# Wide scatter matmuls in three of four edge passes of a graph network: 128 moving columns for 64

## The chip, the cores and the metric

The kernel runs on one core of one Trainium2 chip. The metric is device time of one execution in microseconds; the executions of the kernel before took 5016.37, 5021.48 and 4996.88 us, median 5016.37 us. TensorE is called PE here, its weight loads PEld; VectorE is DVE, ScalarE is ACT, GpSimd is POOL, and the queue that only issues DMAs and moves semaphores is SP.

## The reference

50,000 nodes with 64 features (D = 64) and 50,000 edges `(src, dst)`; the nodes pass four graph layers, each followed by a residual sum and a layer norm. What matters here is that every layer sums per-edge rows into nodes:

```python
out = jax.ops.segment_sum(msgs, row, num_segments=n)          # layer 0, by source
out = jax.ops.segment_sum(transformed, dst, num_segments=n)   # layer 1, xw[r, src] by destination
agg = jax.ops.segment_sum(e, row, num_segments=h.shape[0])    # layer 2, edge MLP, by source
h   = relu(gcn_conv(x, src, dst, W1, b1, n))                  # layer 3, twice a sum by destination
out = gcn_conv(h, src, dst, W2, b2, n) + (x @ W_emb + b_emb)
```

All arithmetic is float32 in the sums.

## The kernel before

The kernel first sorts the edges by source ("S") and by destination ("D") on the chip. A sorted list is 392 tiles of 128 edges. The nodes are 392 buckets of 128 nodes, eight buckets to a bank (`BL = 8`), 49 banks. `stair_pass` is one pass over a sorted list that gathers a row per edge and adds it into its node's bucket. It is called four times: `e0` (list S, with the sort of D beside it), `e1` (list D, layer 1), `e3` and `e4` (list D, the two convolutions of layer 3). The layer 2 pass is another function, `mlp_pass`.

Within a pass the engines work on 784 steps, 16 to a group (`GS = 16`), 49 groups:

- POOL (L1020 to L1028) issues one indirect DMA for each of the 392 tiles, which gathers 128 rows of 64 floats into `msgs`, a ring of `HELD = 128` tiles. It waits for room in that ring, and for the gather eight before.
- SP (L1056 to L1064) waits for each gather's landing in order and counts `s_ready` up.
- DVE (L1137 to L1148) builds, per group, sixteen 128x128 one-hot matrices in one instruction (L1140): it compares the numbers 0 to 127 with the keys of the group's edges. The numbers come from `nodes`, a copy in PSUM of the first 128 columns of the SBUF constant `iota` (L1116). Then it waits until the group's tiles have landed and the banks it needs are ready, and gives the group free (`s_go`).
- PE (L1263 to L1278) does one matmul per step: a one-hot matrix as weights, 64 columns of `msgs` moving, added into a bucket of `ring`, four PSUM banks. Tile and bucket come from registers that are loaded from `order["table"]`. A float32 matmul appears in the trace as two weight loads and two matmuls, so a group has 32 of each.
- ACT (L1397 to L1408) copies a finished bank out (`bank_out`; in `e3` and `e4` scaled, eight instructions) and fills the ring's slot with the start of bank m + 4 (`begin_bank`).

A pass begins with four blank matmuls of 512 columns on the ring (L1241), after which ACT fills it with the starting rows. `e1` ends in a layer norm with transposes on PE (`normed`), `e3` and `e4` in a 64x64 product per node, two nodes per 128 columns (`conv`); these parts begin when all 49 groups are done.

PSUM has eight banks of 512 float32 columns; a pass uses four for `ring`, one for `nodes`, three for `spare` (transposes and small products).

Of the kernel before, what the change touches and what calls it, by code (L numbers as in the profile page):

```python
# [16 lines left out]
P = 128  # L17
N = 50000
D = 64
# [230 lines left out]
class Sorter:  # L250
# [190 lines left out]
    def dve_table(self, dve):  # L441
# [23 lines left out]
        if "halves" in order:  # L465
# [29 lines left out]
                                               ALU.logical_shift_left))  # L495
        self.step(dve, nc.vector.tensor_scalar(self.within[:, :], self.within[:, :], 22, None,
                                               ALU.logical_shift_left))
# [349 lines left out]
def stair_pass(nc, label, K, order, column, source, sums, fresh=None, sort=None, extra=None, turned=None,  # L847
               start=None, scale=None, rows=None, normed=None, conv=None, finish=None):

# [6 lines left out]
    with ExitStack() as ctx:  # L856
# [381 lines left out]
        def _(pe):  # L1238
            pe.wait_ge(s_blank, 1)
            for r in range(RING):  # L1240
                mm = nc.tensor.matmul(ring[:, r * 512:(r + 1) * 512], blank[:, 0:P], blank[:, :], start=True, stop=True)  # L1241
            if begins:
                mm.then_inc(s_begun, 1)
            if fresh is not None:
                pe.wait_ge(s_code, 1)
                for c in range(QUAD):
                    mm = flip128(nc, spare[0][0:PART, c * P:(c + 1) * P], code[:, c * PART:(c + 1) * PART],
                                 K["ident"][:, :])
                mm.then_inc(s_pcode, 1)
                pe.wait_ge(s_codet, 1)  # L1250
                pe.wait_ge(s_chosen, QUAD)
                for half in range(2):
                    for c in range(QUAD):
                        mm = nc.tensor.matmul(spare[1 + half][:, 0:T], codet[:, c, :],
                                              chosen[:, c, half * T:(half + 1) * T], start=c == 0, stop=c == QUAD - 1)
                    mm.then_inc(s_pkeys, 1)
            if extra is not None:
                pe.wait_ge(s_list, 16)
                for c in range(QUAD):
                    mm = flip128(nc, spare[0][0:PART, c * P:(c + 1) * P],  # L1260
                                 entry.bitcast(F32)[:, c * PART:(c + 1) * PART, 3], K["ident"][:, :])
                mm.then_inc(s_pextra, 1)
            for g in range(GROUPS):  # L1263
                _, at = nc.values_load_multi_w_load_instructions(
                    order["table"][0:1, g * GS:(g + 1) * GS], [mybir.EngineType.PE], min_val=0,
                    max_val=((RING * BL - 1) * D << 16) + (HELD - 1) * D,
                    skip_runtime_bounds_check_because="both parts are masked to their rings before they are stored")
                pe.wait_ge(s_go, g + 1)
                for k in range(GS):
                    tile = nc.s_assert_within(  # L1270
                        at[k] & 0xffff, 0, (HELD - 1) * D,
                        skip_runtime_bounds_check_because="the tile is masked to the ring before it is stored")
                    bucket = nc.s_assert_within(
                        at[k] >> 16, 0, (RING * BL - 1) * D,
                        skip_runtime_bounds_check_because="the bucket is masked to the ring before it is stored")
# [16 lines left out]
            if conv is not None:  # L1292
# [34 lines left out]
            if normed is not None:  # L1327
                for c in range(CHUNKS):
# [12 lines left out]

        @block.scalar
        def _(act):
# [19 lines left out]
            def bank_out(m):  # L1363
                r = m % RING
                if rows is not None:
                    held = rows[:, m * 512:(m + 1) * 512]
                else:
                    held = stage[r][:, :]
                if scale is None:
                    nc.scalar.copy(held, ring[:, r * 512:(r + 1) * 512]).then_inc(s_stage, BL)  # L1370
                    return
                for k in range(BL):
                    at = (r * BL + k) * D
                    nc.scalar.activation(held[:, k * D:(k + 1) * D], ring[:, at:at + D], ACT.Identity,  # L1374
                                         scale=scale[:, m * BL + k:m * BL + k + 1]).then_inc(s_stage, 1)

            if not begins:
                act.wait_ge(s_blank, 1)
                act.sem_inc(s_free, RING)
            else:  # L1380
# [16 lines left out]
            for m in range(BANKS):  # L1397
# [6 lines left out]
                act.wait_ge(s_stage, BL * (m + 1))  # L1404
                if not begins:
                    nc.scalar.copy(ring[:, r * 512:(r + 1) * 512], blank[:, :]).then_inc(s_free, 1)
# [1200 lines left out]
def gnn(nc, x, src, dst, rel, ew, W, eW1, eb1, eW2, eb2, nW1, nb1, nW2, nb2, W1, b1, W2, b2, We, be, out):  # L2607
# [20 lines left out]
    with ExitStack() as ctx:  # L2628
# [85 lines left out]
        for order in orders.values():  # L2714
# [4 lines left out]
                 for n, key, payload in (("S", "src", ("dst", "src", "ew")), ("D", "dst", ("src", "rel", None)))}  # L2719
# [5 lines left out]
        rows = holding.enter_context(nc.sbuf_tensor("rows", [P, T * D], F32))[:, :]  # L2725
        stair_pass(nc, "e1", K, orders["D"], 2, xw, None, fresh=listing["D"], start=x1, rows=rows, normed=(x2, x2t))
        mlp_pass(nc, K, orders["S"], rows, x2, x2s, keyrows, ews, messages, sums2,
# [6 lines left out]
        stair_pass(nc, "e3", K, orders["D"], 0, y3, None, start=y3, scale=K["dinv"], rows=rows,  # L2734
                   conv=([w1], spread["1"][:, :], y4))
        stair_pass(nc, "e4", K, orders["D"], 0, y4, None, scale=K["dinv"], rows=rows,
                   conv=([w2, wemb], spread["2"][:, :], None), finish=(x3, out))

# [24 lines left out]
```

## Time and profile before

| | before |
|---|---|
| profiled execution, its time | 5016.37 us |
| its span in the trace | 5014.6 us |
| median of three executions | 5016.37 us |
| mean granted TensorE clock | 0.677 |
| busy: PE, PEld, DVE, ACT, POOL | 3620.0, 2963.1, 2133.0, 1329.9, 2935.3 us |
| `e1` gathers, first start to last start | 1804.5 to 2295.6 us |
| `e3` gathers | 3790.2 to 4278.3 us |
| `e4` gathers | 4366.5 to 4854.6 us |

The profile lists busy time for each engine, the idle time before each group of instructions with what ended it, and the clock that the throttle granted to TensorE as a share of 2.4 GHz (0.50 is 1.2 GHz). An engine that is busy for 70% of a stretch need not bound it: which wait ends last decides, and that is read from the timeline of the stretch. Times of instructions are microseconds from the span's start, and L numbers are lines of the kernel.

### The profile page before, as it was taken

What the parts mean: (1) busy time and instruction counts of PE and PEld (TensorE: products, weight loads), DVE (VectorE), ACT (ScalarE), POOL (GpSimd) and SP (SyncE); (2) the same over time, 40 slices, a digit from 0 to 9 for tenths busy, and PEclk for the clock granted to TensorE, in tenths of its full rate; (3) what the DMA queues carried; (4) which work ended last, traced back from release to release, by engine and by line L of the source; (5) the groups of instructions that cost most, each with busy time, mean ns of one, the idle gap of its engine ahead of it and who ended that gap; (6) DMA issues with size and microseconds to landing.
All of it is one profiled execution on the core that took longest, in us unless ns stands there. A gap on an engine that the chain in (4) does not pass through costs nothing. (4 is left out here: it accounts for less than half of the span.)

```text
span 5014.6 us, 72142 instructions
## 1 busy us (share of the span) xinstructions
PE 3620.0 (72%) x19787; PEld 2963.1 (59%) x19787; DVE 2133.0 (43%) x4838; ACT 1329.9 (27%) x2839; POOL 2935.3 (59%) x2834
## 2 busy tenths in 40 slices
PE   4665457675878246775898889888995777867778
PEld 3331157664333036674798656776774667767678
DVE  8999833435898012223211112432552222522225
ACT  1110001111565101113111345443441222222225
POOL 1777867775778767774677730000116777277753
PEclk9776655555898655555555799999995555755559
DMA  3003211112888331113655655554654111311115
GB/s 128 3 3 104 93 47 52 50 51 76 318 334 314 118 126 27 27 27 145 194 151 148 181 180 180 189 177 170 234 202 152 27 27 27 120 27 27 27 37 181
DMA packets 311482, 589.49 MB, mean 118 GB/s; under 512 B 178785, under 2 KB 180702, under 8 KB 292960
## 3 DMA queue, kind: packets, MB, share of 16 engines
q1 hardware_dynamic: 146819, 465.93, 25.9%
q0 software_dynamic: 87808, 66.01, 6.4%
q10 hardware_dynamic: 76506, 53.12, 3.2%
q8 instruction: 191, 3.13, 0.3%
q14 instruction: 158, 1.29, 0.1%
HBM read 286.68 MB, written 310.95 MB: 119 GB/s over the span
## 5 line engine op out<-in xcount | busy, mean ns | idle before, releaser
L1276 PE MATMUL e_ring<-e_msgs,e_hot 128*128 x6272 | 1387.4, 422 | 584.0 <-DVEq L1148 584.0
L1276 PEld LDWEIGHTS e_ring<-e_msgs,e_hot 128*128 128x128 f32 x6272 | 1351.9, 331 | 621.2 <-issue 621.2
L1025 POOL DMA_INDIRECT e_msgs<-y,index_D x784 | 739.8, 944 | 341.1 <-issue 219.7
L1140 DVE TENSOR_TENSOR e_hot<-e_nodes,keys_D 128x2048 f32<-128x2048 f32 x147 | 336.9, 2292 | 1105.6 <-SPq L1064 1062.6
L603 POOL DMA_INDIRECT list_S<-s_place,s_target x392 | 427.4, 1090 | 212.9 <-issue 118.6
L603 POOL DMA_INDIRECT list_D<-d_place,d_target x392 | 452.6, 1155 | 160.6 <-issue 118.0
L2410 POOL TENSOR_TENSOR n_sq<-n_cent 128x1792 f32<-128x1792 f32 x14 | 44.4, 3172 | 790.4 <-DVE n_cent L2305 790.4
L1584 POOL DMA_INDIRECT m_far<-x,index_S x392 | 403.1, 1028 | 133.9 <-issue 109.1
L1025 POOL DMA_INDIRECT e_msgs<-y,index_S x392 | 397.0, 1013 | 135.4 <-issue 110.3
L1025 POOL DMA_INDIRECT e_msgs<-x_by_relation,index_D x392 | 372.9, 951 | 134.4 <-issue 110.0
L1374 ACT ACTIVATE rows_late<-e_ring,dinv 128x64 f32<-128x64 f32 x784 | 170.9, 329 | 757.7 <-PE e_ring L1276 757.7
L817 PE MATMUL s_p_deg<-s_hot_low,s_hot_high 128*128 128x392 f16 x784 | 234.6, 440 | 182.3 <-DVE s_hot_low L714 180.5
L1734 PE MATMUL m_ring<-rows,m_hot 128*128 x1568 | 338.4, 419 | 23.6 <-DVEq L1681 21.6
L1734 PEld LDWEIGHTS m_ring<-rows,m_hot 128*128 128x128 f32 x1568 | 334.7, 329 | 27.8 <-issue 26.7
L2069 PE MATMUL d_p_w<-wall,d_xt 64*128 64x512 f32 x784 | 227.1, 701 | 75.3 <-DVE d_stage L2028 73.2
L1791 PE MATMUL m_ring<-rows,m_hot 128*128 x1568 | 227.7, 303 | 59.4 <-issue 52.1
L1791 PEld LDWEIGHTS m_ring<-rows,m_hot 128*128 128x128 f32 x1568 | 214.6, 190 | 72.5 <-issue 68.5
L817 PEld LDWEIGHTS s_p_deg<-s_hot_low,s_hot_high 128*128 128x128 f16 x784 | 74.3, 116 | 299.5 <-DVE s_hot_low L714 246.5
L2096 ACT COPY d_stage<-d_p_w 128x512 f32<-128x512 f32 x294 | 160.8, 589 | 164.1 <-PE d_p_w L2069 159.3
L1140 DVE TENSOR_TENSOR e_hot<-e_nodes,keys_S 128x2048 f32<-128x2048 f32 x49 | 112.1, 2287 | 213.7 <-SPq L1064 213.6
L1241 PE MATMUL e_ring<-e_blank 128*128 128x512 f32 x32 | 24.9, 950 | 232.8 <-DVE e_blank L1115 232.8
L1687 DVE TENSOR_TENSOR rows<-m_p,be 128x512 f32<-128x512 f32 x98 | 67.8, 692 | 286.8 <-PE m_p L1761 284.8
(394 smaller groups left out, 5514.0 us busy)
## 6 DMA issues: line engine op xcount, KB each, us to landing
x_by_relation<-d_stage SPq DMA_DIRECT2D x98, 1024.0 KB
m_keyrow<-keys_by_step SPq DMA_DIRECT2D x49, 512.0 KB, 5.2
rows<-pairs_by_edge SPq DMA_DIRECT2D x49, 512.0 KB, 4.0
messages<-rows SPq DMA_DIRECT2D x98, 256.0 KB, 2.1
rows<-messages SPq DMA_DIRECT2D x49, 512.0 KB, 3.9
sums<-m_stage ACTq DMA_DIRECT2D x98, 256.0 KB, 2.3
n_in<-sums SPq DMA_DIRECT2D x14, 1792.0 KB, 8.2
s_xc<-x_padded SPq DMA_DIRECT2D x28, 448.0 KB, 3.8
```

Source lines behind the costliest of these rows:

```text
L603: pool.indirect_dma_start(out=self.listing, out_offset=bass.IndirectOffsetOnAxis(ap=self.target[:, t:t + 1], axis=0), in_=self.place[:, t, ...
L817: mm = nc.tensor.matmul(p_deg[m // QUADS][:, 0:T], hot_high[m % 2][:, j, :], hot_low[m % 2][:, j, :], start=q == 0 and j == 0, stop=q == Q ...
L1025: pool.indirect_dma_start(out=msgs[:, (i % HELD) * D:(i % HELD + 1) * D], out_offset=None, in_=source, in_offset=bass.IndirectOffsetOnAxis ...
L1140: nc.vector.tensor_tensor(hot[g % 2][:, :, :], bc(nodes[:, 0:P].unsqueeze(1), [P, GS, P]), bc(order["keys"][:, g * GS:(g + 1) * GS].unsque ...
L1276: mm = nc.tensor.matmul(ring[:, bass.ds(bucket, D)], hot[g % 2][:, k, :], msgs[:, bass.ds(tile, D)], start=False, stop=False, skip_group_c ...
L1374: nc.scalar.activation(held[:, k * D:(k + 1) * D], ring[:, at:at + D], ACT.Identity, scale=scale[:, m * BL + k:m * BL + k + 1]).then_inc(s ...
L1584: pool.indirect_dma_start(out=far[:, (i % AHEAD) * D:(i % AHEAD + 1) * D], out_offset=None, in_=source, in_offset=bass.IndirectOffsetOnAxi ...
L1687: nc.vector.tensor_tensor(biased[q % 2].rearrange("p (t f) -> p t f", f=HID), p_2[:, :, :], bc(weights["b2"][:, :].unsqueeze(1), [P, QUAD, ...
L1734: mm = nc.tensor.matmul(ring[:, bass.ds(tile, D)], hot[g % HOTS][:, k, :], region[:, bass.ds(bucket, D)], start=False, stop=False, skip_gr ...
L1791: mm = nc.tensor.matmul(ring[:, bass.ds(bucket, HID)], hot[g % HOTS][:, k, :], msgs[:, bass.ds(tile, HID)], start=False, stop=False, skip_ ...
L2069: nc.tensor.matmul(p_w[m % NW][:, :], xt[w % 2][half:half + D, k // 2, :], wall[half:half + D, :], start=True, stop=True).then_inc(s_pw, 1)
L2096: nc.scalar.copy(stage[w % 3][:, k, :], p_w[m % NW][:, :]).then_inc(s_ea, 1)
```

## The change

`stair_pass` gets a flag `wide`, set for `e1`, `e3` and `e4`.

With it each step's matmul moves 128 columns: the 64 columns of the tile twice, by a broadcast view. A bucket then takes 128 columns of PSUM, of which the second 64 are a copy that nothing reads. The ring is still 32 buckets and so takes all eight banks. `nodes` is no longer a copy in PSUM but the SBUF constant itself, and `spare` lies in banks 5 to 7 of the ring. The blank matmuls cover eight banks, four at first and four once `spare` has been used. ACT copies each bank of 512 values in two halves, by views that skip the unused 64 columns, and raises `s_free` once both are in. The table of D holds bucket offsets that are twice as large.

```diff
@@ stair_pass, buffers
-        ring = ps("ring", [P, RING * 512])
-        nodes = ps("nodes", [P, 512])
-        spare = [ps(f"spare{n}", [P, 512]) for n in range(3)]
+        if wide:
+            ring = ps("ring", [P, 2 * RING * 512])
+            nodes = K["iota"]
+            spare = [ring[:, n * 512:(n + 1) * 512] for n in range(5, 8)]
+            s_half = sem("half")
+        else:
...
+        step = 2 * D if wide else D
@@ DVE
-            nc.vector.tensor_copy(nodes[:, 0:P], K["iota"][:, 0:P]).then_inc(s_nodes, 1)
+            if wide:
+                dve.sem_inc(s_nodes, 1)
+            else:
+                nc.vector.tensor_copy(nodes[:, 0:P], K["iota"][:, 0:P]).then_inc(s_nodes, 1)
@@ PE, before the groups
-            if begins:
+            if begins and not wide:
                 mm.then_inc(s_begun, 1)
...
+            if wide:
+                if fresh is not None:
+                    pe.wait_ge(s_keys, 2)
+                for r in range(RING, 2 * RING):
+                    mm = nc.tensor.matmul(ring[:, r * 512:(r + 1) * 512], blank[:, 0:P], blank[:, :],
+                                          start=True, stop=True)
+                if begins:
+                    mm.then_inc(s_begun, 1)
@@ PE, a step
-                    mm = nc.tensor.matmul(ring[:, bass.ds(bucket, D)], hot[g % 2][:, k, :], msgs[:, bass.ds(tile, D)],
-                                          start=False, stop=False, skip_group_check=True)
+                    moved = msgs[:, bass.ds(tile, D)]
+                    if wide:
+                        moved = bc(moved.unsqueeze(1), [P, 2, D])
+                    mm = nc.tensor.matmul(ring[:, bass.ds(bucket, step)], hot[g % 2][:, k, :],
+                                          moved, start=False, stop=False, skip_group_check=True)
@@ ACT
+            def kept(r, h):
+                return ring[:, (2 * r + h) * 512:(2 * r + h + 1) * 512].rearrange("p (t f) -> p t f", f=2 * D)[:, :, 0:D]
+
+            def refill(r, of, s_done):
+                for h in range(2):
+                    nc.scalar.copy(kept(r, h), of[:, h * 256:(h + 1) * 256].rearrange("p (t f) -> p t f", f=D)
+                                   ).then_inc(s_half, 1)
+                halves[0] += 2
+                act.wait_ge(s_half, halves[0])
+                act.sem_inc(s_done, 1)
...
+                if wide and scale is None:
+                    for h in range(2):
+                        nc.scalar.copy(held[:, h * 256:(h + 1) * 256].rearrange("p (t f) -> p t f", f=D), kept(r, h)
+                                       ).then_inc(s_stage, BL // 2)
+                    return
```

The start of `e1` on DVE, before. `keys_D` are the edges' keys, `e_hot` the one-hot matrices; both lie in SBUF, `e_nodes` lies in PSUM:

```order
L1115 MEMSET e_blank 128x512
L1116 COPY e_nodes<-iota 128x128
L1118 TENSOR_TENSOR rows<-iota,keys_D 98x784
L1122 TENSOR_SCALAR rows<-rows,slots 98x784 x4
L1126 COPY index_D<-rows 128x392 x2
L1128 CAST rows<-rows 128x392
L1132 SCALAR_TENSOR_TENSOR keys_D<-keys_D,e_spare 128x392 x2
L1140 TENSOR_TENSOR e_hot<-e_nodes,keys_D 128x2048
L1143 TENSOR_LOAD gates_D
```

The same place in the changed kernel:

```order
L1122 MEMSET e_blank 128x512
L1128 TENSOR_TENSOR rows<-iota,keys_D 98x784
L1132 TENSOR_SCALAR rows<-rows,slots 98x784 x4
L1136 COPY index_D<-rows 128x392 x2
L1138 CAST rows<-rows 128x392
L1142 SCALAR_TENSOR_TENSOR keys_D<-keys_D,e_ring 128x392 x2
L1150 TENSOR_TENSOR e_hot<-iota,keys_D 128x2048
L1153 TENSOR_LOAD gates_D
```

One small copy per pass is gone, and the one-hot instruction, 147 of them in the three passes, now has both its inputs in SBUF. Nothing else moves on DVE.

The start of `e1` on PE, before:

```order
L1241 MATMUL e_ring<-e_blank 128x512 x4
L76 MATMUL e_spare<-ident,rows 98x128 x4
L1254 MATMUL e_spare<-rows 128x392 x8
L1264 TENSOR_LOAD table_D
L1276 REGISTER_ALU
L1276 ISA
L1276 MATMUL e_ring<-e_msgs,e_hot 128x64
```

and in the changed kernel:

```order
L1251 MATMUL e_ring<-e_blank 128x512 x4
L76 MATMUL e_ring<-ident,rows 98x128 x4
L1264 MATMUL e_ring<-rows 128x392 x8
L1271 MATMUL e_ring<-e_blank 128x512 x4
L1284 TENSOR_LOAD table_D
L1299 REGISTER_ALU
L1299 ISA
L1299 MATMUL e_ring<-e_msgs,e_hot 128x128
```

Four blank matmuls come in ahead of the first group, and every step moves 128 columns with the same register work before it. In `e3` and `e4` the eight blank matmuls stand in a row.

## Rows read from the trace of the kernel before

**Rows 1.** Busy time by engine in the gather stretches of `e1` and `e3`.
```profile
core 0: us, PE busy (x) PEld busy (x) DVE busy (x) ACT busy (x) POOL busy (x), PEclk, DMA share, GB/s
1804.00:2296.00 492.00, 348.08 (x1560) 335.27 (x1558) 114.05 (x53) 57.23 (x98) 372.37 (x392) 0.51 0.18 52
3790.00:4279.00 489.00, 346.31 (x1544) 333.63 (x1544) 112.70 (x51) 111.36 (x429) 369.63 (x392) 0.50 0.18 53
```

**Rows 2.** The gather line: ns min/median/max, first to last start; POOL's idle before it.
```profile
L1025 POOL DMA_INDIRECT e_msgs<-y,index_D x784: 938/944/979, 3790.2 to 4854.6; - x196
L1025 POOL DMA_INDIRECT e_msgs<-x_by_relation,index_D x392: 947/952/1010, 1804.5 to 2295.6; - x196
...
  issue: 440.1, 1444
```

**Rows 3.** The page's costliest groups: the one-hot instruction of list D.
```profile
L1140 DVE TENSOR_TENSOR e_hot<-e_nodes,keys_D 128x2048 f32<-128x2048 f32 x147 | 336.9, 2292 | 1105.6 <-SPq L1064 1062.6
```

**Rows 4.** Timeline of `e1`: start, duration, engine, line; a one-hot behind a gather's start.
```profile
2249.12 0.95 POOL L1025 DMA_INDIRECT e_msgs<-x_by_relation,index_D  x1 [0.30 <-DMA e_msgs<-x_by_relation,index_D]
2249.21 2.29 DVE L1140 TENSOR_TENSOR e_hot<-e_nodes,keys_D 128x2048 f32<-128x2048 f32 x1 [7.79 <-SPq L1064]
...
2250.37 0.95 POOL L1025 DMA_INDIRECT e_msgs<-x_by_relation,index_D  x1 [0.30 <-issue]
```

**Rows 5.** Timeline of `e1`, elsewhere: a one-hot just ahead of a gather's start.
```profile
1833.41 2.29 DVE L1140 TENSOR_TENSOR e_hot<-e_nodes,keys_D 128x2048 f32<-128x2048 f32 x1 [8.83 <-SPq L1064]
1833.44 0.95 POOL L1025 DMA_INDIRECT e_msgs<-x_by_relation,index_D  x1 [0.31 <-issue]
```

**Rows 6.** Timeline of `e0`: a compare with both inputs in SBUF beside gathers.
```profile
701.31 0.95 POOL L1025 DMA_INDIRECT e_msgs<-y,index_S  x1 [0.30 <-issue]
701.54 3.02 DVE L337 TENSOR_TENSOR e_part_h<-e_bhb,iotab 128x2744 bf16<-128x2744 bf16 x1 [6.73 <-SPq L1064]
702.56 2.82 POOL L1025 DMA_INDIRECT e_msgs<-y,index_S  x1 [0.30 <-issue]
```

**Rows 7.** Timeline, placing list D: float32, both inputs in SBUF, beside an indirect DMA.
```profile
1568.34 2.02 DVE L2007 TENSOR_TENSOR d_cent<-d_value,d_mean 128x1792 f32<-128x1792 f32 x1
1569.25 1.94 POOL L603 DMA_INDIRECT list_D<-d_place,d_target  x1 [0.30 <-issue]
```

**Rows 8.** Timeline of `e1`'s end: last gather, last group, last bank out.
```profile
2295.59 0.95 POOL L1025 DMA_INDIRECT e_msgs<-x_by_relation,index_D  x1 [0.30 <-issue]
2299.49 7.08 PE L1276 MATMUL e_ring<-e_msgs,e_hot 128*128 x32 [4.08 <-DVEq L1148]
2306.67 0.58 ACT L1370 COPY rows<-e_ring 128x512 f32<-128x512 f32 x1 [10.58 <-PE e_ring L1276]
```

**Rows 9.** Busy, clock (PEclk): `mlp_pass` moving 64, then 128 columns; `e1`'s norm.
```profile
2425.00:2780.00 355.00, 331.42 (x1534) 327.75 (x1533) 60.38 (x47) 54.81 (x94) 276.05 (x260) 0.51 0.56 150
3140.00:3400.00 260.00, 210.34 (x1458) 198.05 (x1458) 101.44 (x45) 105.99 (x181) 0.00 (x0) 1.00 0.54 174
2300.00:2400.00 100.00, 55.30 (x203) 35.80 (x202) 45.08 (x64) 43.05 (x78) 41.72 (x14) 0.50 0.52 212
```

**Rows 10.** Timeline: 128-column group of `mlp_pass`; `e3`'s first products' weight loads, and later ones.
```profile
3299.88 4.61 PE L1791 MATMUL m_ring<-rows,m_hot 128*128 x32 [0.99 <-issue]
...
4292.90 1.78 PEld L1316 LDWEIGHTS e_ring<-w,e_msgs 128*128 128x128 f32 x8 [0.27 <-ACT e_msgs L1428]
...
4297.62 0.97 PEld L1316 LDWEIGHTS e_ring<-w,e_msgs 128*128 128x128 f32 x8
```

**Rows 11.** Timeline of `e3`'s start: blank matmuls, first fill, first group.
```profile
3790.26 6.28 PE L1241 MATMUL e_ring<-e_blank 128*128 128x512 f32 x8 [26.87 <-DVE e_blank L1115]
...
3796.62 2.14 ACT L1357 COPY e_ring<-rows_late 128x512 f32<-128x512 f32 x4 [19.49 <-PE e_ring L1241]
...
3808.22 7.08 PE L1276 MATMUL e_ring<-e_msgs,e_hot 128*128 x32 [11.68 <-DVEq L1148]
```

**Rows 12.** The line of the 256-column ACT copy: ns min/median/max, starts.
```profile
L1477 ACT COPY e_hot<-e_spare x56: 360/372/372, 2317.3 to 2409.3; 128x256 f32<-128x256 f32 x56
```

More of the change, by code:

```diff
@@ L495, in dve_table @@
                                                ALU.logical_shift_left))
-        self.step(dve, nc.vector.tensor_scalar(self.within[:, :], self.within[:, :], 22, None,
+        self.step(dve, nc.vector.tensor_scalar(self.within[:, :], self.within[:, :], 22 if "halves" in order else 23, None,
                                                ALU.logical_shift_left))
@@ L847, in stair_pass @@
 def stair_pass(nc, label, K, order, column, source, sums, fresh=None, sort=None, extra=None, turned=None,
-               start=None, scale=None, rows=None, normed=None, conv=None, finish=None):
+               start=None, scale=None, rows=None, normed=None, conv=None, finish=None, wide=False):
     with ExitStack() as ctx:
@@ L872, in stair_pass @@
         blank = sb("blank", [P, 512])
-        ring = ps("ring", [P, RING * 512])
-        nodes = ps("nodes", [P, 512])
-        spare = [ps(f"spare{n}", [P, 512]) for n in range(3)]
+        if wide:
[4 more added lines that the diff above has]
+        else:
+            ring = ps("ring", [P, RING * 512])
+            nodes = ps("nodes", [P, 512])
+            spare = [ps(f"spare{n}", [P, 512]) for n in range(3)]
+        step = 2 * D if wide else D
         s_land = K["slots_dma"]
@@ L1265, in _ @@
                     order["table"][0:1, g * GS:(g + 1) * GS], [mybir.EngineType.PE], min_val=0,
-                    max_val=((RING * BL - 1) * D << 16) + (HELD - 1) * D,
+                    max_val=((RING * BL - 1) * step << 16) + (HELD - 1) * D,
                     skip_runtime_bounds_check_because="both parts are masked to their rings before they are stored")
@@ L1327, in _ @@
             if normed is not None:
+                if wide:
+                    pe.wait_ge(s_stage, BL * BANKS)
                 for c in range(CHUNKS):
@@ L1351, in load_first @@
                 act.dma_start(first[b % RING][:, :], begin[:, b * 512:(b + 1) * 512]).then_inc(s_first[b % RING], 16)
-            def begin_bank(b):
+            halves = [0]
+            def kept(r, h):
[7 more added lines that the diff above has]
+                act.sem_inc(s_done, 1)
+            def begin_bank(b):
+                if wide:
+                    if start is not None:
+                        act.wait_ge(s_rows[b * 512 // ROWS], 16)
+                    refill(b % RING, rows[:, b * 512:(b + 1) * 512], s_free)
+                    return
                 if rows is not None:
@@ L1372, in bank_out @@
                 for k in range(BL):
-                    at = (r * BL + k) * D
+                    at = (r * BL + k) * step
                     nc.scalar.activation(held[:, k * D:(k + 1) * D], ring[:, at:at + D], ACT.Identity,
@@ L1378, in _ @@
                 act.wait_ge(s_blank, 1)
+                if wide:
+                    act.wait_ge(s_half, 1)
+                    halves[0] = 1
                 act.sem_inc(s_free, RING)
@@ L1404, in _ @@
                 act.wait_ge(s_stage, BL * (m + 1))
-                if not begins:
+                if wide and not begins:
+                    refill(r, blank, s_free)
+                elif not begins:
                     nc.scalar.copy(ring[:, r * 512:(r + 1) * 512], blank[:, :]).then_inc(s_free, 1)
@@ L2725, in gnn @@
         rows = holding.enter_context(nc.sbuf_tensor("rows", [P, T * D], F32))[:, :]
-        stair_pass(nc, "e1", K, orders["D"], 2, xw, None, fresh=listing["D"], start=x1, rows=rows, normed=(x2, x2t))
+        stair_pass(nc, "e1", K, orders["D"], 2, xw, None, fresh=listing["D"], start=x1, rows=rows, normed=(x2, x2t), wide=True)
         mlp_pass(nc, K, orders["S"], rows, x2, x2s, keyrows, ews, messages, sums2,
@@ L2734, in gnn @@
         stair_pass(nc, "e3", K, orders["D"], 0, y3, None, start=y3, scale=K["dinv"], rows=rows,
[L2735 removed]
+                   conv=([w1], spread["1"][:, :], y4), wide=True)
         stair_pass(nc, "e4", K, orders["D"], 0, y4, None, scale=K["dinv"], rows=rows,
[L2737 removed]
+                   conv=([w2, wemb], spread["2"][:, :], None), finish=(x3, out), wide=True)
 _INS = ["x", "src", "dst", "edge_type_8", "edge_weight1", "L1_gnn_W", "L2_gnn_eW1", "L2_gnn_eb1",
```

5 lines of the change are left out of this document (4 added, 1 removed).

## The prediction

> **What bounds the kernel now.** I read four views in this order. First the busy time of the three changed passes: in a gather stretch PE is busy for 71% and POOL for 76%, so neither count decides [rows 1]. PE's clock is granted at 0.50 to 0.51 throughout, its lower level. Then the line of the gathers: 392 of them take 0.95 us each, and POOL's idle time before them is nearly all issue, 440.1 us in 1444 times, 0.305 us each; none of it is a wait for room in `msgs` or for PE [rows 2]. So a gather costs POOL 0.95 + 0.30 = 1.25 us, and 391 times that is 489 to 491 us, which is what lies between the first and the last start (1804.5 to 2295.6) [rows 2]. Third, who waits for whom: the one-hot instruction's idle time is 1062.6 of 1105.6 us a wait for SP, which reports landed gathers [rows 3]. Last the end of a pass: from the last gather's start (2295.59) 3.9 us pass until the last group starts, and that takes 7.08 us [rows 8].
>
> So the three passes are paced by POOL's issue of gathers. PE needs 7.08 us for a group, for which POOL needs eight gathers, 10 us. Only PE's last group of a pass, and what comes behind it, lies on the path. Whatever makes a gather longer is paid in full.
>
> **The wider matmul.** At the low clock it costs nothing I can see: the first products of `e3`'s convolution move 128 columns, and their halves follow each other every 1.78/8 = 0.22 us [rows 10]; the halves of a 64-column step come every 7.08/32 = 0.22 us [rows 8]. The moving columns don't set the pace of either. What it may bring is the clock. In `mlp_pass` a stretch that moves 64 columns keeps PE busy for 93% and stays at 0.51; one that moves 128 columns with PE busy for 81% stands at 1.00 [rows 9]. The new groups move 128 columns, but with three to four microseconds of rest in each 10 to 11, so the clock may rise in part. At 1.00 such a group takes 4.61 us [rows 10], not 3.5, since the register work between steps does not get faster. In the stream this is worth nothing, as PE waits for POOL. At a pass's end it is worth 0 to 7.08 - 4.61 = 2.5 us, three times: 0 to 7.5 us. The convolutions behind it could start warm: `e3`'s halves come every 0.22 us at first and every 0.97/8 = 0.12 us five microseconds later [rows 10], so at most 3 us each for `e3` and `e4`. `e1`'s norm runs at 0.50 [rows 9] and has 14 chunks of 7 turns of two transposes; if the clock stayed up there, with 2 x 0.1 us per turn and all 98 turns on the path, it would bring some 20 us. That stretch already moves 128 columns and stays low, so I take none of it. Together I take 5 us, from bounds 0 and 7.5 + 6 + 20 = 34 us.
>
> **The fills.** Four more blank matmuls are eight halves, 6.28 us at the old place [rows 11]. ACT's fill of four banks becomes eight half copies of 0.37 us [rows 12], 3.0 us for 2.14. In `e3` the ring is then ready at 3796.6 + 6.3 + 3.0 = 3805.9, and the first group starts at 3808.22 [rows 11]: hidden by the gathers of its tiles. In `e4` the first group is up to 2 us late, in `e1` up to 1 us; PE catches up at 3 us a group, and POOL, which has a ring of 128 tiles ahead, does not notice. If that cover were gone it would be 6 us, once per pass. Per bank ACT needs 0.15 us more for a fill and in `e1` 0.16 us more for the way out (2 x 0.37 against 0.58) [rows 8, 12]; it is busy for 57 of 492 us [rows 1] and works beside PE. On the path stands only the last way out of `e1`, 0.2 us. Sum of this part: 0 to 18 us, of which I take 1 us.
>
> **The one-hot compare.** Its first input moves from PSUM to SBUF, so both inputs are now in SBUF. Its own time should stay 2.29 us [rows 3]: a float32 instruction with both inputs in SBUF takes 2.02 us for 1792 values [rows 7], which for 2048 gives 2.02 + 256/1792 x 1.87 = 2.29. The question is what POOL does beside it. With the input in PSUM, the gather that starts at 2250.37 inside the compare takes 0.95 us as any other [rows 4]. In a compare of `e0` both inputs are in SBUF: the gather that is already under way when it starts (0.23 us before) keeps 0.95 us, the one that starts inside it takes 2.82 us and ends 0.82 us after the compare [rows 6]. The same holds for all seven compares of that line (2.63 to 2.82 us, each time an end 0.82 or 0.83 us after the compare, one with the previous gather only 0.03 us ahead), and for float32 with another indirect DMA: 1.94 us, ending 0.83 us after DVE [rows 7]. So an indirect DMA that starts inside such an instruction is held until it ends and then needs another 0.82 us.
>
> The Trainium skill (SBUF — State Buffer, "Who interferes with whom") says that a DVE instruction with two SBUF inputs contends with a GpSimd instruction that reads SBUF; on the same list it says that `tensor_tensor` was not seen to stall a DMA, and infers that generating descriptors needs only the write side. By the second half this change would cost nothing here; the trace disagrees with it, 2.82 us against 0.95 [rows 6].
>
> The price per group follows from where the compare starts. I read all 147 of the three passes against the gather before: 141 start 0.00 to 0.52 us after a gather's start, on average 0.09 [rows 4], and 6 just ahead of the next one [rows 5]. This phase is set by the landing of a gather issued well before, which the stall eight gathers earlier doesn't move. In the 141, the next gather starts 1.25 - 0.09 = 1.16 us into the compare, so it is held for 2.29 - 1.16 + 0.82 - 0.95 = 1.0 us; in the 6, for 2.29 - 0.07 + 0.82 - 0.95 = 2.1 us. 141 x 1.005 + 6 x 2.1 = 154 us. Nothing hides it, since POOL has no other slack. Bounds: 0 if the hold didn't come; about 22 us more if the 18 compares that start within 0.02 us of a gather's start also catch that gather (18 x 1.25); and 147 x 2.17 = 319 us if all did.
>
> **Sum.** From the profiled execution, 5016.37 us (span 5014.6 and 1.8 around it; it is itself the median of the three): + 154 for the gathers, + 1 for the fills, - 5 for the clock = 5166 us. The passes grow from 10.0 to about 11.1 us a group.
>
> **Rivals.**
> (a) The gathers aren't held: for it speaks only that those rows are of other instructions than this one. Then only the clock and the fills act: 5016 + 1 - 5 = 5012 us, no change.
> (b) Faster: the clock rises inside the groups and stays up behind the last group of each pass, through `e1`'s norm, and gathers aren't held. It gives 5016 + 1 - 34 = 4983 us. It decides only if (a) holds too, as 34 us don't cover 154. Against it: the two held DMAs [rows 6, 7], and the norm's 0.50 with 128 columns [rows 9].
> (c) The compare catches the gather that starts beside it as well, in most groups, since the margin is under 0.1 us: if a small delay (the SBUF input, or another way of SP's count) moved the phase ahead of the gather, up to 319 us instead of 154: 5331 us. Against it: the seven of line L337, which start in the same phase and caught only the next.
> (d) The hold is real but shorter for this compare, as its inputs are broadcast views that may be read less often, say half: 5016 + 77 - 4 = 5089 us. Against it: L337's inputs are broadcast views too, and it shows the full length [rows 6].
>
> **Chances.** My forecast 0.88, (a) 0.04, (b) 0.01, (c) 0.04, (d) 0.03. The forecast's own range: below, the whole 34 us of the clock and a few more for the phase (5130); above, the 22 us and some of the fills' 18 (5200). That leaves out (a), (b), (c), (d), 12 in 100, and some of the edges. An effect under 0.5% (25 us) can't be told from none in three executions. Faster 0.01, same 0.04, slower 0.95.
>
> **What the profile would show.** The one-hot line at 2.29 us as before; gathers of list D with a median still at 0.95 but a longest of 2 us or more, one in eight near 1.95 us, ending 0.82 us after a compare; POOL busy some 50 us longer in each pass; the passes' gather stretches near 541 us. `e0` unchanged, 0.95 us median. PEclk in the passes between 0.5 and 0.9; if PE's groups drop below 7 us while the passes get no shorter, PE did not bound them. The forecast is wrong if gathers beside a compare keep 0.95 us, or if a pass grows by 100 us.

## The result

The changed kernel is slower: 5153.31 us, the median of four executions (5138.61 to 5171.21), against 5018.92 us for the kernel before, also four (4996.88 to 5022.22). The ratio is 1.0276, with a 95% interval of 1.0247 to 1.0307. (Ratios here and below are estimated from the executions of both kernels and can lie a few thousandths beside the quotient of the two medians.) The forecast of 5166 us had the sign and the mechanism, and was 13 us too high.

The profiled execution of the changed kernel took 5153.23 us, with a span of 5151.4 us, so the two profiled spans differ by 136.8 us. First the head of its page and the costliest groups that answer to [rows 3] (line, engine, operation, tiles, count; busy us and mean ns; idle time before, with its releaser):

```profile
span 5151.4 us, 72537 instructions
...
PE 3445.5 (67%) x19811; PEld 2783.7 (54%) x19811; DVE 2135.4 (41%) x4835; ACT 1346.1 (26%) x3035; POOL 3074.9 (60%) x2834
...
L1299 PE MATMUL e_ring<-e_msgs,e_hot 128*128 x6272 | 1213.8, 382 | 890.5 <-DVEq L1158 890.5
...
L1032 POOL DMA_INDIRECT e_msgs<-y,index_D x784 | 841.6, 1073 | 337.8 <-issue 220.0
L1150 DVE TENSOR_TENSOR e_hot<-iota,keys_D 128x2048 f32<-128x2048 f32 x147 | 337.4, 2295 | 1254.0 <-SPq L1071 1254.0
```

PE is busy for less than before, POOL for more. The compare itself has not changed (2295 ns, 2292 before). The next view is the line of the gathers, which answers to [rows 2] (ns as minimum, median and maximum; start of the first and of the last):

```profile
L1032 POOL DMA_INDIRECT e_msgs<-y,index_D x784: 940/944/2977, 3830.0 to 4993.0; - x196
L1032 POOL DMA_INDIRECT e_msgs<-y,index_S x392: 947/952/3336, 653.4 to 1165.0; - x196
L1032 POOL DMA_INDIRECT e_msgs<-x_by_relation,index_D x392: 947/952/2664, 1794.2 to 2334.2; - x196
```

The medians stand where they stood; only the longest have gone from 979 and 1010 ns to 2977 and 2664. So a minority of the gathers carries the loss. The timeline of `e1` shows which ones (start, duration, engine, line, idle time before):

```profile
2282.84 0.95 POOL L1032 DMA_INDIRECT e_msgs<-x_by_relation,index_D  x1 [0.30 <-DMA e_msgs<-x_by_relation,index_D]
2282.91 2.29 DVE L1150 TENSOR_TENSOR e_hot<-iota,keys_D 128x2048 f32<-128x2048 f32 x1 [8.73 <-SPq L1071]
...
2284.10 1.93 POOL L1032 DMA_INDIRECT e_msgs<-x_by_relation,index_D  x1 [0.30 <-issue]
2286.33 0.95 POOL L1032 DMA_INDIRECT e_msgs<-x_by_relation,index_D  x1 [0.30 <-issue]
```

The compare ends at 2285.20, the gather that started inside it at 2286.03, 0.83 us later. The gather that had begun 0.07 us ahead of the compare keeps its 0.95 us. This is [rows 4] with one gather stretched, and the shape of [rows 6]. In each of the three passes exactly 49 gathers are longer than 1.3 us, one for each compare, and what stands above the median gather is 49.1, 50.9 and 51.2 us: 151.2 us. The last view is busy time by stretch (us of PE, PEld, DVE, ACT and POOL, the granted clock, DMA), the gathers of `e1`, `e3` and `e4` and then `e1`'s norm, beside [rows 1, 9]:

```profile
1794.00:2334.00 540.00, 291.81 (x1567) 276.90 (x1566) 113.98 (x52) 64.94 (x195) 420.87 (x391) 0.75 0.16 47
3830.00:4369.00 539.00, 291.49 (x1552) 276.78 (x1552) 112.29 (x49) 117.05 (x482) 419.85 (x392) 0.74 0.17 48
4454.00:4993.00 539.00, 294.96 (x1552) 279.88 (x1552) 112.20 (x49) 117.05 (x482) 419.85 (x392) 0.73 0.12 27
2340.00:2440.00 100.00, 55.13 (x203) 34.45 (x202) 45.92 (x66) 43.56 (x80) 43.85 (x14) 0.52 0.54 221
```

POOL gained 48.5 us of busy time in `e1` (372.37 before) and 50.2 in `e3` (369.63), and each stretch grew by about the same. The clock rose from 0.50 to about 0.74 and PE's work fell by some 55 us per pass, which bought nothing, because PE had been waiting already.

The whole difference, from the starts of the first and last gathers in the two traces:

| stretch | before | after | difference |
|---|---|---|---|
| start to the first gather of `e1` | 1804.5 | 1794.2 | -10.3 |
| `e1`, first to last gather | 491.1 | 540.0 | +48.9 |
| to the first gather of `e3` | 1494.6 | 1495.8 | +1.2 |
| `e3` | 488.1 | 538.8 | +50.7 |
| to the first gather of `e4` | 88.2 | 85.0 | -3.2 |
| `e4` | 488.1 | 539.1 | +51.0 |
| to the end | 160.0 | 158.4 | -1.6 |

The three passes add 150.6 us. The first row is, but for the last 0.3 us, work that the change doesn't touch: `e0`'s last gather starts at 1165.0 us, at 1175.0 in the trace of before. It comes up again below.

### The profile page after: what moved, and what is told of

It is laid out like the page before. It is cut to its first block and busy times, and to the rows that moved or that the text cites. A ratio compares the mean times of both kernels' runs of the same rounds, so it can differ in the third digit from the quotient of the medians.

```text
span 5151.4 us, 72537 instructions
## 1 busy us (share of the span) xinstructions
PE 3445.5 (67%) x19811; PEld 2783.7 (54%) x19811; DVE 2135.4 (41%) x4835; ACT 1346.1 (26%) x3035; POOL 3074.9 (60%) x2834
## 5 line engine op out<-in xcount | busy, mean ns | idle before, releaser
L1299 PE MATMUL e_ring<-e_msgs,e_hot 128*128 x6272 | 1213.8, 382 | 890.5 <-DVEq L1158 890.5
L1299 PEld LDWEIGHTS e_ring<-e_msgs,e_hot 128*128 128x128 f32 x6272 | 1177.4, 293 | 928.7 <-issue 928.4
L1032 POOL DMA_INDIRECT e_msgs<-y,index_D x784 | 841.6, 1073 | 337.8 <-issue 220.0
L1150 DVE TENSOR_TENSOR e_hot<-iota,keys_D 128x2048 f32<-128x2048 f32 x147 | 337.4, 2295 | 1254.0 <-SPq L1071 1254.0
L603 POOL DMA_INDIRECT list_S<-s_place,s_target x392 | 420.7, 1073 | 213.3 <-issue 118.9
L1032 POOL DMA_INDIRECT e_msgs<-x_by_relation,index_D x392 | 421.8, 1076 | 134.6 <-issue 110.0
L1724 DVE TENSOR_SCALAR m_hot<-m_keyrow,slots 128x2048 f32<-128x2048 f16 x49 | 63.5, 1298 | 285.4 <-DMA m_keyrow<-keys_by_step 144.4
```

What stands on the lines that cost most here:

```text
L603: pool.indirect_dma_start(out=self.listing, out_offset=bass.IndirectOffsetOnAxis(ap=self.target[:, t:t + 1], axis=0), in_=self.place[:, t, ...
L1032: pool.indirect_dma_start(out=msgs[:, (i % HELD) * D:(i % HELD + 1) * D], out_offset=None, in_=source, in_offset=bass.IndirectOffsetOnAxis ...
L1150: nc.vector.tensor_tensor(hot[g % 2][:, :, :], bc(nodes[:, 0:P].unsqueeze(1), [P, GS, P]), bc(order["keys"][:, g * GS:(g + 1) * GS].unsque ...
L1299: mm = nc.tensor.matmul(ring[:, bass.ds(bucket, step)], hot[g % 2][:, k, :], moved, start=False, stop=False, skip_group_check=True)
```

## Experiments

Two questions were open. Is it the SBUF input of the compare that costs the time, or something else that came with the wide ring? And what sets the size of each hold: the compare's second SBUF input, its length, its phase? My theory: a gather that starts inside a DVE instruction with both inputs in SBUF ends 0.82 us after it. The rival: the wide ring's matmuls, fills or the way out of the ring slow POOL down.

**One part alone, and the other input.** The first kernel is the one before with only the compare's first input taken from SBUF; PE and ACT stay narrow. The second also reads the keys from a copy in PSUM, so that one input is in SBUF again, the other one this time.

```diff
 on the kernel before:
-bc(nodes[:, 0:P].unsqueeze(1), [P, GS, P]),
+bc((nodes if label == "e0" else K["iota"])[:, 0:P].unsqueeze(1), [P, GS, P]),
 the second kernel in addition:
+nc.vector.tensor_copy(nodes[:, :], order["keys"][:, 0:32 * GS]).then_inc(s_inpsum, 1)
+nc.vector.tensor_copy(spare[0][:, 0:17 * GS], order["keys"][:, 32 * GS:STEPS]).then_inc(s_inpsum, 1)
...
+there = (nodes if g < 32 else spare[0])[:, g % 32 * GS:(g % 32 + 1) * GS]
```

> The kernel before with one edit: in e1, e3 and e4 the one-hot compare reads its first input from the SBUF constant and not from the copy in PSUM. Matmuls stay at 64 columns, ring, fills and copies as before. If the hold of gathers by a compare with two SBUF inputs is the whole cause: one gather per compare held for 1.0 us (49 long gathers in each pass), gather stretches near 540 us each as in the changed kernel, clock in the passes at 0.50, 5019 + 152 = 5171 us, ratio 1.030; a little slower than the changed kernel, which has the clock's gain on top. Rival, that the wide matmul with its eight banks and doubled PSUM writes costs the time: 5019 us, stretches of 488 to 491 us. Rival, that each costs a part: in between, near 5090 us.

> The kernel before, with the compare's inputs exchanged between the memories in e1, e3 and e4: the numbers 0 to 127 come from SBUF, as in the changed kernel, and the keys from PSUM, into which two copies put them at the start of each pass (about 1 us per pass, beside gathers). So the compare has one SBUF input as in the kernel before, but the other one. If what holds gathers is that both inputs are in SBUF: no held gathers behind the compares (perhaps one at the copies, 1 us per pass), 5019 to 5022 us. Rival, that reading the constant in SBUF is what collides, whatever the other input is: as with both in SBUF, 5171 us.

Measured against the kernel before on the same chip (5017.42 us): the SBUF input alone takes 5170.99 us, ratio 1.0316 (1.0273 to 1.036). Both inputs swapped take 5006.65 us, ratio 0.9995 (0.9973 to 1.0018). The timeline of `e3` in the first, with the group of matmuls to show that PE is as before:

```profile
4002.83 0.95 POOL L1025 DMA_INDIRECT e_msgs<-y,index_D  x1 [0.30 <-issue]
4002.97 2.29 DVE L1140 TENSOR_TENSOR e_hot<-iota,keys_D 128x2048 f32<-128x2048 f32 x1 [8.75 <-SPq L1064]
...
4003.16 7.09 PE L1276 MATMUL e_ring<-e_msgs,e_hot 128*128 x32 [3.95 <-DVEq L1148]
4004.08 2.00 POOL L1025 DMA_INDIRECT e_msgs<-y,index_D  x1 [0.30 <-issue]
```

and in the second, at the same place:

```profile
4006.00 0.94 POOL L1026 DMA_INDIRECT e_msgs<-y,index_D  x1 [0.30 <-issue]
4006.07 2.29 DVE L1149 TENSOR_TENSOR e_hot<-iota,e_nodes 128x2048 f32<-128x2048 f32 x1 [6.36 <-SPq L1065]
...
4007.24 0.94 POOL L1026 DMA_INDIRECT e_msgs<-y,index_D  x1 [0.30 <-issue]
```

The same instruction, 2.29 us long and in the same phase, holds the next gather with two inputs in SBUF (2.00 us) and not with one (0.94 us). In the first the gathers of the three passes stand 155.4 us over the median, with 49 held in each; in the second 0.6 us, with none held. That `iota` is read from SBUF isn't enough, and in the kernel before the keys in SBUF weren't either; it takes both inputs. The rival is out: the narrow kernel shows the whole loss with matmuls of 7.09 us.

**The size follows the phase.** Here a `memset` of a PSUM bank (0.48 us) stands ahead of each compare in the kernel just shown, so that the compare starts later within the gather beside it.

```diff
+if label != "e0":
+    nc.vector.memset(spare[0][:, :], 0.0)
```

> The kernel of the run sbuf_nodes (64-column matmuls, both compare inputs in SBUF) with one blank instruction of DVE more ahead of each compare of e1, e3 and e4: a memset of 512 columns of an unused PSUM bank, some 0.45 to 0.5 us, which touches no SBUF. It moves the compare's start from 0.09 to about 0.56 us behind a gather's start. If a gather that starts inside the compare is held until its end, the hold is 0.91 us + this offset, so 1.4 to 1.5 us for 1.0 us, and the time is 5171 + 147 x 0.47 = 5240 us. Rival, that each compare costs POOL a fixed time, whenever it starts (DVE and POOL share a port by turns): 5171 us. Rival, that a later start lets a part go free: under 5171 us.

It took 5245.99 us, ratio 1.0441 (1.039 to 1.0492) to 5029.99 us. The timeline of `e3`:

```profile
4110.35 0.94 POOL L1025 DMA_INDIRECT e_msgs<-y,index_D  x1 [0.30 <-issue]
4110.54 0.48 DVE L1141 MEMSET e_spare<- 128x512 f32 x1 [8.79 <-SPq L1064]
...
4110.93 2.27 DVE L1142 TENSOR_TENSOR e_hot<-iota,keys_D 128x2048 f32<-128x2048 f32 x1
4111.60 2.42 POOL L1025 DMA_INDIRECT e_msgs<-y,index_D  x1 [0.30 <-issue]
```

Here the gather starts 0.67 us into the compare instead of 1.1, ends at 4114.02, 0.82 us after it, and so takes 2.42 us. Over the passes the compare starts on average 0.66 to 0.70 us after a gather's start, and the mean hold is 1.59 us (233.5 us for 147). The hold of a gather that starts inside the compare is the rest of the instruction and 0.82 us, less the 0.95 us that it takes anyway: 2.29 - 1.25 + 0.82 - 0.95 = 0.91 us plus the offset, 1.00 at 0.09 and 1.59 at 0.68. The gather beside it that had begun is untouched in 145 of the 147 groups. In the other two it had started 0.32 and 0.06 us ahead of the compare, but inside the `memset`, and was held to 0.82 us behind the compare as well (3.41 and 3.15 us). In the changed kernel and in the one with the SBUF input alone no gather that had begun ahead of a compare was held, even with a lead under 0.02 us; why these two were stays open.

**Cut the instruction.** If the hold ends with the single instruction, a gather that starts in one of four short ones should be let go at the end of that one. In the changed kernel each compare is cut in four; in one version the pieces follow at once, in the other each piece but the first waits until one more gather has landed, to spread them.

```diff
+for q in range(4 if wide else 1):
+    part = slice(q * GS // 4, (q + 1) * GS // 4) if wide else slice(0, GS)
+    width = GS // 4 if wide else GS
 the next two lines only in the version that waits:
+    if label != "e0" and g >= 1 and g < GROUPS - 3 and q > 0:
+        dve.wait_ge(s_ready, tiles + q)
+    op = nc.vector.tensor_tensor(
+        hot[g % 2][:, part, :], bc(nodes[:, 0:P].unsqueeze(1), [P, width, P]),
+        bc(order["keys"][:, g * GS:(g + 1) * GS][:, part].unsqueeze(2), [P, width, P]), ALU.is_equal)
+op.then_inc(s_hot, 1)
```

> The changed kernel with each one-hot compare cut into the same four, but one right behind the other, some 2.4 us in all. If the hold lasts until the end of the one instruction inside which the gather starts: the gather that starts 1.16 us into the row is in the second or third quarter and is held for 0 to 0.6 us in place of 1.0, 0 to 88 us in sum, 5010 to 5100 us, middle 5055. Rival, that DVE keeps POOL out for the whole row of instructions: 5150 us or a little more. Rival, that it can slip in at once between them: 5011 us.

> The changed kernel (wide matmuls, both inputs in SBUF), with each one-hot compare cut into four of 128x512 elements, some 0.69 us each, and each but the first put off until one more gather has landed; the last three groups of a pass aren't put off. Landings come 1.25 us apart and 0.09 us behind a gather's start, so a quarter runs from 0.09 to 0.78 us after a start and no gather starts inside one. If held starts are the cause: nearly no long gathers (the last groups and a few with another phase, under 10 a pass), stretches of 490 to 496 us, and the time is what wide matmuls are worth without the hold, 5019 - 8 = 5011 us, at most 5025. Rival, that two SBUF inputs slow POOL by what they read, however it is cut up, or that the wide matmul costs it: near 5150 us.

Back to back: 5016.88 us, ratio 1.0007 (0.9983 to 1.0032) to the kernel before: nearly all of the loss is gone, with the wide ring and two SBUF inputs still there. The gathers stand 11.2 us over the median, for 151.2. The timeline of `e3`:

```profile
4017.84 0.94 POOL L1032 DMA_INDIRECT e_msgs<-y,index_D  x1 [0.30 <-issue]
4017.95 2.50 DVE L1153 TENSOR_TENSOR e_hot<-iota,keys_D 128x512 f32<-128x512 f32 x4 [7.53 <-SPq L1071]
...
4019.09 0.98 POOL L1032 DMA_INDIRECT e_msgs<-y,index_D  x1 [0.30 <-issue]
```

and the stretch of `e1` (busy time, clock, DMA), 495 us for 540:

```profile
1801.00:2296.00 495.00, 300.04 (x1567) 284.97 (x1565) 124.67 (x201) 64.74 (x195) 375.10 (x392) 0.72 0.20 51
```

The four pieces take 2.50 us together and one alone 0.69 (below), so they follow each other every 0.60 us and the second ends 1.29 us in. The gather starts in it, 1.14 us in, and ends 1.14 + 0.98 = 2.12 us in, 0.83 us behind that piece and 0.38 us ahead of the end of the four. That is why so little is left, where I had expected 5055 us as the middle: in the usual phase the gather starts so late in the second piece that this piece's end + 0.82 us is hardly later than the end that it would have had anyway.

The version that waits missed what I had expected of it: 5044.63 us, ratio 1.0074 (1.0047 to 1.0102), slower than the one without waits. The timeline of `e3`:

```profile
4004.63 0.69 DVE L1155 TENSOR_TENSOR e_hot<-iota,keys_D 128x512 f32<-128x512 f32 x1 [5.61 <-SPq L1071]
...
4005.75 0.69 DVE L1155 TENSOR_TENSOR e_hot<-iota,keys_D 128x512 f32<-128x512 f32 x1 [0.42 <-SPq L1071]
4005.80 1.46 POOL L1032 DMA_INDIRECT e_msgs<-y,index_D  x1 [0.30 <-issue]
4007.05 0.69 DVE L1155 TENSOR_TENSOR e_hot<-iota,keys_D 128x512 f32<-128x512 f32 x1 [0.61 <-SPq L1071]
4007.56 1.00 POOL L1032 DMA_INDIRECT e_msgs<-y,index_D  x1 [0.31 <-issue]
```

I had taken it that a piece which waits for a landing starts behind a gather's start, as the compare does. The second piece starts 0.05 us ahead of one instead, and that gather is held for the whole piece: 0.64 + 0.82 = 1.46 us. In the three passes 53, 47 and 42 gathers took over 1 us, and all gathers stand 50.7 us over the median. Waiting for a landing doesn't fix the phase to within a tenth of a microsecond, and a tenth decides here.

**Is the wide matmul worth anything, then?** With the hold out of the way the two forms can be compared: the narrow kernel with the SBUF input and the compare in four pieces, and the wide one again, on one chip.

```diff
 on the narrow kernel with the SBUF input:
+cuts = 1 if label == "e0" else 4
+for q in range(cuts):
+    part = slice(q * GS // cuts, (q + 1) * GS // cuts)
...
```

> The kernel of the run sbuf_nodes (64-column matmuls, both compare inputs in SBUF) with the compares of e1, e3 and e4 in four pieces, one right behind the other, as in wide_quarters. Beside wide_quarters of the same call it shows what the wide matmul with its fills is worth by itself. By the hold: gather stretches of 491 to 494 us, about 11 us of holds, 5017 + 11 = 5028 us. By the clock's gain at the passes' ends as the changed kernel's trace has it (0.7 us for each last group, 2 to 3 us for each convolution's start), wide_quarters is 5 to 10 us faster than this one. Rival, that the wide matmul brings nothing: both the same.

> The same kernel as the run wide_quarters, beside narrow_quarters on one chip: 5017 us, 5 to 10 us less than narrow_quarters if the wide matmul is worth its clock gain, the same if not.

Narrow: 5025.05 us (5000.54 to 5035.7), ratio 0.9999 (0.9983 to 1.0015) to 5020.63 us. Wide: 5019.55 us (4996.64 to 5032.87), ratio 0.9993 (0.9972 to 1.0014), twelve executions each. The clock differs clearly, 0.675 against 0.755 over the span; the times don't. I had expected the wide one to be 5 to 10 us faster. The medians differ by 5.5 us, but the two intervals leave room for some 10 us either way, so these runs show neither a gain nor a loss.

**The same hold elsewhere in the kernel before.** [rows 6, 7] show it in stages that the change doesn't touch. If the theory holds, cutting those instructions must make the kernel before faster. One version cuts the four instructions with two SBUF inputs in the placing of the lists (L1991, L1996, L2007, L2019); the next also cuts the compares of L337 and the `tensor_scalar` of `mlp_pass` (L1671); the last adds all cuts to the wide kernel with its compare in four.

```diff
-nc.vector.tensor_tensor(cent[:, :, :], value[:, :, :], bc(mean[:, :].unsqueeze(2), [P, CH, D]),
-                        ALU.subtract).then_inc(s_c, 1)
+for a in range(0, CH, 7):
+    op = nc.vector.tensor_tensor(cent[:, a:a + 7, :], value[:, a:a + 7, :],
+                                 bc(mean[:, a:a + 7].unsqueeze(2), [P, 7, D]), ALU.subtract)
+op.then_inc(s_c, 1)
 the next version in addition, at L1671 (and L337 in four pieces):
+for a in range(0, GS * P, 512):
+    op = nc.vector.tensor_scalar(hot[g % HOTS][:, :, :].rearrange("p k e -> p (k e)")[:, a:a + 512],
+                                 keyrow[g % HOTS][:, a:a + 512], K["slots"][:, 0:1], None, ALU.is_equal)
```

> The kernel before with one edit outside the changed passes. While POOL places list D (392 indirect DMAs, 1217 to 1788 us), DVE runs four instructions of 2.02 us with both inputs in SBUF for each of 14 chunks of the norm (L1991, L1996, L2007, L2019); the DMAs that end 0.82 us behind one of them are 65 us longer in sum than the median. Here each of the four is cut into four pieces of 448 values, one right behind the other. If a hold ends with the instruction that it met, the 65 us become about 10, and POOL paces this stage: 5017 - 50 = 4967 us, at least 35 us faster. Rival, that DVE or ACT paces the placing (the pieces cost DVE some 15 us more): 5017 us or slower, with the DMAs shorter and POOL's waits longer.

> As cut_place, and also cut into four: the compares of the sort (L337, seven beside the gathers of e0 and 14 in the placing, 20 us of holds) and the one-hot compare of mlp_pass (L1671, a tensor_scalar of 1.29 us, 18 to 33 us of holds beside m_far's gathers). If all these stages are paced by POOL: 4967 - 12 - 8 - 20 = 4927 us. If the gathers of mlp_pass have slack, as the edge network behind them is paced by PE: 4947 us.

> The wide matmuls of the changed kernel with its compares in quarters (the run wide_quarters, 5017 us) and all cuts of cut_all. It differs from cut_all in the wide matmul, its fills and 11 us of holds that the quarters leave in the three passes. If the wide matmul is worth 8 us at the passes' ends: the same as cut_all within 5 us. Rival, that the wide matmul itself costs or brings 20 us or more: cut_all and this one then differ by as much.

Against 5029.99 us: 4950.82 us, ratio 0.9871 (0.982 to 0.9923); 4931.82 us, ratio 0.9822 (0.9765 to 0.9879); 4941.42 us, ratio 0.9838 (0.9795 to 0.9881). All three beat both kernels. By the ratios the first gains 65 us, where 50 were expected, and the second 90, as expected. The last two can't be told apart, nor the first from the second by their times alone. The groups of POOL's indirect DMAs by line (busy us, mean ns), of the kernel before:

```profile
L603 POOL DMA_INDIRECT list_D<-d_place,d_target x392 | 452.6, 1155 | 160.6 <-issue 118.0 <-DVEq L557 41.4 <-DMA list_D<-d_place,d_target 1.2
L603 POOL DMA_INDIRECT list_S<-s_place,s_target x392 | 427.4, 1090 | 212.9 <-issue 118.6 <-DVEq L557 93.8 <-DMA list_S<-s_place,s_target 0.6
L1584 POOL DMA_INDIRECT m_far<-x,index_S x392 | 403.1, 1028 | 133.9 <-issue 109.1 <-POOLq L81 14.6 <-DMA m_far<-x,index_S 10.1
```

and of the version with all these cuts:

```profile
L606 POOL DMA_INDIRECT list_S<-s_place,s_target x392 | 407.2, 1039 | 214.2 <-issue 118.5 <-DVEq L560 95.1 <-DMA list_S<-s_place,s_target 0.6
L606 POOL DMA_INDIRECT list_D<-d_place,d_target x392 | 396.1, 1010 | 160.8 <-issue 118.5 <-DVEq L560 41.7 <-DMA list_D<-d_place,d_target 0.6
...
L1587 POOL DMA_INDIRECT m_far<-x,index_S x392 | 382.0, 974 | 133.1 <-issue 112.8 <-POOLq L81 13.9 <-DMA m_far<-x,index_S 6.4
```

List D gives back 56.5 us and `m_far` 21.1. List S gives 20.2, but that group stands anywhere between 406.4 and 434.5 us in profiles of kernels that don't touch it, so it counts for nothing.

## Why the prediction came out as it did

**What paces the passes: right.** POOL's gathers do. PE's busy time fell by some 55 us a pass and the pass grew by what POOL's gathers grew.

**The hold: right, and its size too.** Predicted 154 us from 141 holds of 1.005 and 6 of 2.1 us; the trace has 147 held gathers and 151.2 us over the median. Six of them took over 2.3 us, held for 1.4 to 2.0 us where I had 2.1; the other 141 were held for 1.00 us on average. The phase stayed as I had argued: leaving out those that start just ahead of the next gather, the compare starts on average 0.09, 0.10 and 0.11 us after a gather's start, against 0.09 before. The argument that a stall eight gathers earlier leaves the phase alone is borne out by these numbers. The case priced at up to 22 us, that a compare within 0.02 us of a gather's start also catches that gather, didn't come: seven compares of the changed kernel stand so close, and no gather that had begun took over 0.97 us. Two readings were too round. One of the 141 compares starts 0.99 us behind a gather and not within 0.52. And beside the 440.1 us of issue POOL's idle time has 36.6 us in 120 times put down to a landed gather, each no longer than an issue, and 134.3 us in four waits ahead of the passes. Neither moves the sum.

The sentence of the Trainium skill (SBUF — State Buffer, "Who interferes with whom") that I weighed, that `tensor_tensor` was not seen to stall a DMA, is again not what this case shows: at least 1.89 us for 0.95, 147 times of 147, gone when one input moved to PSUM. Another sentence of the Trainium skill in that section says of DVE in a 2-port perf mode that whoever issues first gets the shared ports for the whole instruction and the other blocks. The cut compares, `tensor_tensor` instructions, show a hold of the same kind: the gather waits for the end of one piece and not for the end of the four.

**The fills: right as far as they can be seen.** I took 1 us. In `e3` the timeline answers to [rows 11]:

```profile
3836.08 3.60 PE L1271 MATMUL e_ring<-e_blank 128*128 128x512 f32 x8
...
3839.72 3.06 ACT L1385 COPY e_ring<-rows_late 128x256 f32<-128x256 f32 x8 [22.78 <-PE e_ring L1271]
...
3850.04 6.48 PE L1299 MATMUL e_ring<-e_msgs,e_hot 128*128 x32 [10.37 <-DVEq L1158]
```

The ring is ready at 3842.78 and the first group starts 7.3 us later; the fill's 3.06 us are the 3.0 that I had. The second half of the blank matmuls took 3.60 us for the 6.28 that I had added; the clock was granted at 1.00 by then (3836.0 to 3839.7 us), where the first half ran at 0.50 and 0.64.

**The clock: small, as predicted, but with its parts not each told apart.** The last group of each pass takes 6.41, 6.30 and 6.54 us for 7.08. Here are the ends of `e1` and `e3`, beside [rows 8, 10]:

```profile
2338.08 6.41 PE L1299 MATMUL e_ring<-e_msgs,e_hot 128*128 x32 [6.63 <-DVEq L1158]
...
4372.65 6.30 PE L1299 MATMUL e_ring<-e_msgs,e_hot 128*128 x32 [6.59 <-DVEq L1158]
...
4382.16 0.97 PEld L1339 LDWEIGHTS e_ring<-w,e_msgs 128*128 128x128 f32 x8 [0.53 <-ACT e_msgs L1481]
```

The first products of `e3`'s convolution start warm, 0.97 us for eight halves instead of 1.78. The stretches between `e3` and `e4` and behind `e4` are 3.2 and 1.6 us shorter, 4.8 us together, for the 5 us taken. The stretch between `e1` and `e3` is 1.2 us longer, though, and `e1`'s norm runs at 0.52, so the 20 us that I had not taken weren't there. A single pair of profiles doesn't resolve more.

**What missed.** The sum gave +150 us against the profiled execution of before; the spans differ by +136.8. The passes gave 150.6 us where I had 154 for holds. The step that failed is the silent one, that everything ahead of the first changed pass takes what it took: it took 10.3 us less. The change doesn't touch that code. 6.7 us of POOL's busy time there stand in one group, the placing of list S, 420.7 us for 427.4, and the same group varies from 406.4 to 434.5 us over the profiles of this case with that code unchanged. The range should have been drawn from that spread, some 28 us, as well as from the unknown costs. The sum also started from a single profile, with that group at 427.4 us, in the upper part of what it shows. The other 3 us are the holds' size, above all that of the six long ones.

**The rivals.** (a), worked out at 5012 us for gathers that aren't held, is nearly what the cut compare shows, 5016.88 us with 11.2 us of holds left; but for the compare as the change has it, it is refuted. (b)'s larger gain of the clock isn't seen in any wide kernel: `e1`'s norm stands at 0.52 or 0.53. (c), the phase moved ahead of the gather in most groups, didn't come in the changed kernel, but starts just ahead of a gather are real: they are what spoiled the version whose pieces wait. (d), half a hold for broadcast inputs, is refuted by 1.03 us for each compare (151.2/147).

## What to carry to other kernels

On a kernel paced by indirect DMAs from POOL, ask of every DVE instruction beside them where its inputs lie. One input in PSUM kept the gathers at 0.95 us here, and the instruction cut in short ones left 11 of 151 us of holds; a constant in PSUM that looks like waste may be there for that. When a change makes a waiting engine faster, look at who it waits for before counting a gain: here PE's 55 us a pass were worth nothing that could be measured, and one operand's place cost 150 in all.

## What I had not expected of the hardware

A `tensor_scalar` from SBUF to SBUF with one tensor input also holds gathers, and even one that has begun. In `mlp_pass` of the kernel before, where it does 2048 values in 1.29 us:

```profile
2436.96 1.80 POOL L1584 DMA_INDIRECT m_far<-x,index_S  x1 [0.30 <-issue]
2437.35 1.29 DVE L1671 TENSOR_SCALAR m_hot<-m_keyrow,slots 128x2048 f32<-128x2048 f16 x1 [7.06 <-PE m_ring L1734]
...
2499.81 1.29 DVE L1671 TENSOR_SCALAR m_hot<-m_keyrow,slots 128x2048 f32<-128x2048 f16 x1 [5.62 <-PE m_ring L1734]
2500.30 1.61 POOL L1584 DMA_INDIRECT m_far<-x,index_S  x1 [0.30 <-issue]
```

The second gather starts inside the instruction and ends 0.81 us after it, as with `tensor_tensor`. The first had begun 0.39 us ahead and ends 0.12 us after the instruction, 0.85 us late. Of the 42 gathers under way when one of these 49 instructions starts, the 15 that had begun at most 0.39 us before all end 0.12 us after it; of the 27 that had begun at least 0.47 us before, 22 keep their time. In the changed kernel a `tensor_tensor` compare never did that to a gather that had begun. What differs between the two I haven't tested. And the placing of the lists had carried holds of the same kind all along: cutting four instructions there made the kernel before 1.3% faster (0.9871), with 50.8 us less in the group of list D (452.6 to 401.8), while the wide ring's clock moved no median beyond its interval.
